# A two-layer vision tower on eight cores: expert loop, two attentions and the quantised last layer reordered, GpSimd's work handed in part to ScalarE

## The diff under test

Six things in one. (1) In both attentions' surroundings dummies are added or moved, and in the first the second group's row sums come ahead of the class products. (2) In the loop most of VectorE's products are merged in pairs, some dummies go, and one fill comes ahead of one second matmul. (3) Behind the loop the residual's matmuls come ahead of the wait for the loop's result. (4) In the second attention both groups' shift and exponential come ahead of the normalisations. (5) The last layer goes group by group; GpSimd adds the bias first and no longer subtracts ROUND from the weights: ScalarE does, with its bias input, as it does for the activations when it copies their fp32 transposes. (6) W1 comes in two transfers of 128 partitions, one of them later, the unused rows filled with zeros.

```diff
-    def vector(self, dve, values_copied, sums_alone=False):
+    def vector(self, dve):
         copy = self.nc.vector.tensor_copy
-        self.shift(dve, 0)
-        self.normalise(dve, 0)
-        dve.wait_ge(values_copied, 1)
-        self.shift(dve, 1)
-        self.normalise(dve, 1)
+        for p in range(GROUPS):
+            self.shift(dve, p)
+        for p in range(GROUPS):
+            self.normalise(dve, p)
         self.copy_sums(dve, copy, 0, 1)
         self.copy_turned(dve, copy, 1, 1)
-        if not sums_alone:
-            self.copy_sums(dve, copy, 1, 1)
-    def scalar(self, act, copy_values, meanwhile=None, sums_alone=False):
+        self.copy_sums(dve, copy, 1, 1)
+    def scalar(self, act, copy_values):
         copy = self.nc.scalar.copy
         self.scalar_exp(act, 0)
+        self.scalar_exp(act, 1)
         copy_values()
         self.copy_turned(act, copy, 0, 0)
         self.copy_turned(act, copy, 0, 1)
-        self.scalar_exp(act, 1)
-        if meanwhile is not None:
-            meanwhile()
         self.copy_sums(act, copy, 0, 0)
         self.copy_turned(act, copy, 1, 0)
         self.copy_sums(act, copy, 1, 0)
-        if sums_alone:
-            self.copy_sums(act, copy, 1, 1)
...
+                def w1_in_turn(h):
+                    sp.dma_start(w1[:, h, :], ins[f"w1_half{h}"]).then_inc(loaded_w1, 16)
+                    sp.wait_ge(loaded_w1, 16 * (h + 1))
                 await_pack(sp, "keys0")
                 in_turn("sums0")
                 in_turn("choice")
-                for j in range(HH):
-                    sp.dma_start(w1[QUAD * j:QUAD * j + R_, :, :], ins["w1_rows"][j]).then_inc(loaded_w1, 16)
-                    if j % 2 == 1:
-                        sp.wait_ge(loaded_w1, 16 * (j + 1))
-                sp.dma_start(w1[R_:128:QUAD, :, :], ins["w1_bias"]).then_inc(loaded_w1, 16)
+                w1_in_turn(0)
                 in_turn("w2")
                 in_turn("experts")
+                w1_in_turn(1)
                 in_turn("ffn")
...
                 attn0.scores(pe, 1)
                 pe.wait_ge(attn0.shifted, 1)
                 values(xnT0, held["wv0"], v0_done, range(PER, IMAGES), SECOND_VBANK)
+                stay_warm(2, 0)
                 attn0.turn(pe, 0, undivided=True)
                 attn0.turn(pe, 1, undivided=True)
                 pe.wait_ge(tables_spread, ROWS_SPREAD)
                 pe.wait_ge(v0_ready, 2)
                 for p in range(GROUPS):
                     attn0.weighted_sums(pe, p)
+                def add_rows(h, p):
+                    nc.tensor.matmul(ps[0:GT, 1 + p, 0:E], ident[0:GT, 0:GT], h[:, p, :], start=True, stop=False)
                 await_pack(pe, "sums0")
                 pe.wait_ge(tables_spread, ALL_SPREAD)
-                row_sums(0)
-                attn0.await_sums(pe, 1)
+                pe.wait_ge(hb0_ready, 1)
+                for p in range(GROUPS):
+                    add_rows(hb0, p)
+                    row_sums(p)
+                stay_warm(1, 7)
                 by_classes(value_classes, UT0[:, :, :].rearrange("p g t -> p (g t)"), VALUE_BANKS, o0_classed)
-                row_sums(1)
-                def add_rows(h, p):
-                    nc.tensor.matmul(ps[0:GT, 1 + p, 0:E], ident[0:GT, 0:GT], h[:, p, :], start=True, stop=False)
+                stay_warm(3, 7)
                 def project_out(p, w, src, done, begun=False):
                     for g in range(HG):
@@ -746,9 +746,6 @@
                                                 stop=g == HG - 1)
                     last.then_inc(done, 1)
-                pe.wait_ge(hb0_ready, 1)
-                for p in range(GROUPS):
-                    add_rows(hb0, p)
                 for p in range(GROUPS):
                     pe.wait_ge(o0_ready, 2 * p + 2)
                     project_out(p, held["wp0"], OT0, out0_done, begun=True)
...
-                pe.wait_ge(loaded_w1, 16 * (HH + 1))
+                pe.wait_ge(loaded_w1, 16)
                 pe.wait_ge(h1_ready, GROUPS)
                 fill(0)
...
                 await_pack(pe, "experts")
                 await_pack(pe, "w2")
-                stay_warm(2, 5)
+                stay_warm(1, 5)
                 fill(1)
                 biases(0)
                 fill(2)
@@ -860,10 +857,11 @@
                 turn_weights(3)
                 second(2)
                 fill(5)
+                pe.wait_ge(loaded_w1, 32)
                 fill(FILLS, 0)
                 fill(FILLS, 1)
+                fill(FILLS + 1)
                 second(3)
-                fill(FILLS + 1)
                 second(4)
                 biases(1)
                 fill(FILLS + 2)
@@ -871,9 +869,9 @@
                 second(5)
                 for f in range(FILLS + 3, 2 * FILLS):
                     fill(f)
-                    if f > FILLS + 3:
+                    if FILLS + 3 < f < 2 * FILLS - 1:
                         pe.wait_ge(s_copied, 1)
-                        stay_warm(3 if f < 2 * FILLS - 1 else 2, SHARES_BANK)
+                        stay_warm(2, SHARES_BANK)
                     second(f - 3)
...
                                                 start=c == columns.start, stop=c == columns.stop - 1)
                     last.then_inc(w_totalled, 1)
+                pe.wait_ge(hb1_ready, 1)
+                for p in range(GROUPS):
+                    add_rows(hb1, p)
+                stay_warm(2, 4)
                 pe.wait_ge(comb_ready, 1)
                 for j in range(2):
                     last = nc.tensor.matmul(ps[0:G_, 0, 0:NT], held["G1"][:, j, :], comb[:, j, :], start=j == 0,
                                             stop=j == 1)
                 last.then_inc(g1_done, 1)
                 total_sizes(0, slice(0, 2))
-                pe.wait_ge(hb1_ready, 1)
-                for p in range(GROUPS):
-                    add_rows(hb1, p)
                 pe.wait_ge(gated_ready, 1)
                 for p in range(GROUPS):
                     nc.tensor.matmul(ps[0:GT, 1 + p, 0:E], gated[:, group(p)], held["G2"][:, :], start=False,
                                      stop=True).then_inc(g2_done, 1)
-                stay_warm(11, 5)
+                stay_warm(8, 5)
...
                 total_sizes(1, slice(2, 3))
-                stay_warm(1, 0)
+                stay_warm(2, 0)
                 pe.wait_ge(q1_ready, 1)
                 pe.wait_ge(k1_ready, 1)
                 attn1.scores(pe, 0)
                 pe.wait_ge(w_scaled, 6)
-                values(xnT2, held["wv1"], v1_done)
+                stay_warm(3, 7)
                 attn1.scores(pe, 1)
                 pe.wait_ge(attn1.shifted, 1)
-                stay_warm(5, attn1.BANK[0] + 3)
+                values(xnT2, held["wv1"], v1_done, bank=SECOND_VBANK)
+                stay_warm(7, 0)
                 attn1.turn(pe, 0)
-                stay_warm(2, attn1.sums_bank(0))
+                stay_warm(2, 2)
                 pe.wait_ge(v1_ready, 1)
                 attn1.weighted_sums(pe, 0)
-                stay_warm(4, 0)
                 attn1.turn(pe, 1)
                 attn1.await_sums(pe, 0)
                 project_out(0, held["wp1"], UT1, out1_done)
@@ -943,29 +942,30 @@
                 project_out(1, held["wp1"], UT1, out1_done)
-                stay_warm(18, 7)
-                for p in range(GROUPS):
+                pe.wait_ge(w_whole, 1)
+                for p in range(GROUPS):
+                    stay_warm((10, 5)[p], 3)
                     pe.wait_ge(x_quantised, p + 1)
                     for a in range(2):
-                        last = nc.tensor.transpose(bank_bf16(EC, 2 + p, 2 * GT)[:, a * GT:(a + 1) * GT],
-                                                   xq[:, p, a * EC:(a + 1) * EC], held["identb"][0:GT, 0:GT])
+                        last = nc.tensor.transpose(ps[0:EC, 3, (2 * p + a) * GT:(2 * p + a + 1) * GT],
+                                                   xq[:, p, a * EC:(a + 1) * EC], ident[0:GT, 0:GT])
                     last.then_inc(x_turned, 1)
-                pe.wait_ge(w_rounded, 3)
-                for p in range(GROUPS):
+                    stay_warm(1, 0)
                     pe.wait_ge(x_copied, p + 1)
                     for n in (1, 0):
                         for a in range(2):
                             last = nc.tensor.matmul(ps[0:GT, 4 + 2 * p + n, :], xqT[p][:, a * GT:(a + 1) * GT],
                                                     w_q[0][:, a, n * FF:(n + 1) * FF], start=a == 0, stop=a == 1)
                         last.then_inc(up_done, 1)
-                stay_warm(20, 3)
-                for p in range(GROUPS):
+                for p in range(GROUPS):
+                    stay_warm((19, 4)[p], 1)
                     pe.wait_ge(y_quantised, p + 1)
                     for a in range(4):
-                        last = nc.tensor.transpose(bank_bf16(128, 2 + p, 4 * GT)[:, a * GT:(a + 1) * GT],
```

(180 more changed lines are left out.)

17 lines of the change are left out of this document (removed).

## The computation

```python
h = tok(x)                                            # 16x16 patches @ W + b
h = h + attn0(layernorm(h))     # 12 heads of 16, relative-position tables on keys and values
h = h + experts(layernorm(h))   # the block of the loop
h = h + attn1(layernorm(h))     # norm_scale/bias, rotary, causal, sinks, output * rezero
h = h + ffn(layernorm(h))       # bitlinear

# experts: 8 sets of 64 experts, 4 chosen by each token in each set
z = einsum('nd,sdr->nsr', xf, P); scores = einsum('nsr,smr->nsm', z, C)
topv, topi = top_k(scores, 4);    w = softmax(topv)
h = gelu(einsum('nsr,nskrh->nskh', z, W1[sidx, topi]) + b1g)
yl = einsum('nskh,nskhr->nskr', h, W2[sidx, topi]) + b2g
comb = einsum('nskr,nsk->nsr', yl, w)
out = gelu(comb @ G1 + g1b) @ G2 + g2b

# ffn
def activation_quant(x):
    scale = 127.0 / max(max(abs(x), axis=-1), 1e-5)
    return clip(round(x * scale), -128, 127) / scale
def weight_quant(w):
    scale = 1.0 / max(mean(abs(w)), 1e-5)
    return clip(round(w * scale), -1, 1) / scale
def bitlinear(x, w, g):
    return einsum('bsd,od->bso', activation_quant(rmsnorm(x, g)), weight_quant(w))
up, gate = split(bitlinear(x, w_in, g_in), 2)         # w_in: 1024 x 192
y = bitlinear(silu(gate) * up, w_out, g_out)          # w_out: 192 x 512
```

## The kernel as it stood

| | us |
|---|---|
| median of 3 runs (118.13 to 123.36) | 118.52 |
| the profiled execution's own time | 117.36 |
| its span on the slowest core (113.1 to 115.5) | 115.5 |
| busy: PE, PE weight loads, DVE, ACT, POOL | 100.1, 68.9, 69.7, 57.3, 32.3 |
| of PE: matmuls of zeros, 101 | 26.7 |
| mean granted TensorE clock, cores | 0.964 to 0.992 |

### Profiler output for the unedited kernel

One profiled execution on the slowest core, in us unless ns is written; L12 is line 12 of the kernel. 1 busy time (PEld: TensorE's weight loads), 2 busy tenths in 40 slices (PEclk: granted clock), 3 DMA queues, 4 the chain that ended last, 5 costly groups with the idle time before them and its releaser, 6 DMA issues.

```text
span 115.5 us, 3487 instructions; the slowest of 8 cores (113.1 to 115.5 us)
## 1 busy us (share of the span) xinstructions
PE 100.1 (87%) x1514; PEld 68.9 (60%) x1514; DVE 69.7 (60%) x175; ACT 57.3 (50%) x109; POOL 32.3 (28%) x52
## 2 busy tenths in 40 slices
PE   5999799785988997989999999797998798959951
PEld 2577599664965654668877657546685275333430
DVE  5003322673396479899997994173558834957871
ACT  5001512754302738787867888436163537458420
POOL 8001785000000029100040000004999995004000
PEclk9999999999599999999999999999999999995997
DMA  3893544480903742857800000000000000000001
GB/s 76 187 282 124 158 117 155 92 97 0 182 6 68 318 120 47 339 244 207 329 0 6 6 0 0 6 0 0 0 6 0 6 3 0 0 0 9 0 0 38
DMA packets 2338, 9.31 MB, mean 81 GB/s; under 512 B 573, under 2 KB 1102, under 8 KB 1870
## 3 DMA queue, kind: packets, MB, share of 16 engines
q1 hardware_dynamic: 2320, 9.08, 28.2%
q10 hardware_dynamic: 2, 0.00, 0.0%
HBM read 8.97 MB, written 0.11 MB: 79 GB/s over the span
## 4 chain that ended last, share of the span: by engine, by line
PE 56%; DVE 16%; POOL 15%; ACT 6%; issue 5%; DVEq 0%; POOLq 0%
PE banks L595 11%; PE banks L789 9%; PE banks L837 6%; PE banks L702 5%; POOL w_in_rounded L1419 5%; PE banks L665 5%; ACT hidden L1043 4%; POOL pack_ffn_f L1410 3%; POOL pack_ffn_f L1415 3%; PE banks L682 3%; PE banks L801 3%; POOL w_out_rounded L1419 2%; PE banks L958 2%; DVE ln_xn L113 2%; DVE OT L1141 1%
## 5 line engine op out<-in xcount | busy, mean ns | idle before, releaser
L595 PE MATMUL banks<-zeros 128*128 128x512 bf16 x101 | 26.7, 404 | 1.2 <-DVE zeros L1115 1.2
L1198 DVE TENSOR_TENSOR hidden<-hidden,weights_by_expert 128x864 f32<-128x864 f32 (+1 forms) x22 | 21.5, 1025 | 1.4 <-ACT hidden L1043 1.2
L1043 ACT ACTIVATE hidden<-banks 128x864 f32<-128x864 f32 (+1 forms) x22 | 18.2, 866 | 4.7 <-PE banks L789 4.4
L595 PEld LDWEIGHTS banks<-zeros 128*128 128x128 bf16 x101 | 9.7, 103 | 12.2 <-issue 2.9
L604 ACT ACT_TABLE_LOAD x10 | 12.8, 1283 | 1.4 <-PEq L1608 1.3
L789 PE MATMUL banks<-z_by_head,w_by_row 17*128 17x144 f32 x256 | 11.9, 300 | 0.6 <-ACT hidden L1043 0.4
L789 PEld LDWEIGHTS banks<-z_by_head,w_by_row 17*128 17x128 f32 x256 | 9.4, 184 | 3.8 <-ACT hidden L1043 2.7
L138 ACT ACTIVATE ln_rstd<-ln_mean_var,pack_first_f 72x1 f32<-72x1 f32 x6 | 1.8, 294 | 16.0 <-DVE ln_mean_var L107 15.9
L837 PE MATMUL banks<-hidden,pack_w_f 128*16 128x144 f32 x256 | 9.6, 287 | 0.0
L1410 POOL TENSOR_SCALAR pack_ffn_f<-pack_ffn_f,w_inverse 128x192 f32<-128x192 f32 (+1 forms) x6 | 3.8, 653 | 20.0 <-DVE w_units L1241 20.0
L103 DVE BATCH_NORM_STATS2 ln_stats<-banks 72x6 f32<-72x192 f32 x6 | 2.1, 355 | 11.0 <-PE banks L665 7.6
(11 more groups left out here) (179 smaller groups left out, 177.1 us busy)
## 6 DMA issues: line engine op xcount, KB each, us to landing
pack_ffn_f<-in_pack_ffn_f_dram SPq DMA_DIRECT2D x1, 1760.0 KB, 7.7
pack_attention_f<-in_pack_attention_f_dram SPq DMA_DIRECT2D x1, 1452.5 KB, 5.9
w_by_row<-in_w_rows_dram SPq DMA_DIRECT2D x4, 256.0 KB
pack_w_f<-in_pack_w_f_dram SPq DMA_DIRECT2D x1, 1024.0 KB, 4.9
pack_sums_f<-in_pack_sums_f_dram SPq DMA_DIRECT2D x1, 656.0 KB, 4.8
pack_qkv_f<-in_pack_qkv_f_dram SPq DMA_DIRECT2D x1, 594.0 KB, 7.7
pack_choice_f<-in_pack_choice_f_dram SPq DMA_DIRECT2D x1, 512.0 KB, 3.4
x_and_tok_w<-in_emb_dram SPq DMA_DIRECT2D x1, 504.0 KB, 6.4
```

The lines of the kernel that those rows point to most:

```text
L595: nc.tensor.matmul(ps[:, bank, :], zeros[:, 0:128], zeros[:, :], start=True, stop=True)
L1043: nc.scalar.activation(hidden[:, at:at + width].rearrange("p (b n) -> p b n", b=banks), ps[:, bank:bank + banks, 0:run], ACT.Gelu_apprx_ta ...
L1198: nc.vector.tensor_tensor(own, own, weights, ALU.mult).then_inc(mult_done, 1)
```

## A guess before measuring

It took TensorE, VectorE and ScalarE to bind up to 72 us, then GpSimd. About 2.1 us gained ahead, a later KT copy, a shorter attention and 0.3 in the last layer gave 117.8 us, range 115.7 to 119.8.

## On the chip

The edit cost 4.1% of the run time.

The changed kernel takes 123.3 us (median; 122.65 to 124.88), the kernel before 118.32 us beside it (117.83 to 123.36). The ratio is 1.041, with a 95% interval of 1.037 to 1.045: slower, outside the forecast range of 115.7 to 119.8 us. In some executions of every kernel the cores of a die run longer at a lower granted clock; the ratios are taken from the others alone. The profiled execution took 123.36 us, its slowest core 121.1 us.

The account below looks back on a forecast made before the run.

Parts of the forecast that it names:

- The blocked copy: Before the second attention: ScalarE's subtraction, waiting for GpSimd, makes the copy of KT start near 84.8 us, not 83.15.
- paid back in the second attention: From the copy of KT, 1.7 us late: interleaved softmaxes need about 11.4 instead of 13.1 us; last layer reached about 96.7, as before.
- side case: Blocked copy costs all it can, merged products starve second matmuls: 119.6 us; over 2% slower also needs lower clock, chance 0.11.
- the sum: Whole kernel: about 2.1 us gained ahead, not all arriving; a span of 115.1 beside 115.5 us, 0.4 to 0.8 us faster.
- The last layer by groups: In the last layer: work by groups overlaps better, but fp32 transposes and three table loads stay; gain 0.3 us.
- Ahead of the second attention: Gains from the second group's shares, the expert loop and behind the loop: about 2.1 us in sum.
- Taking the second group's shares early: Ahead of the class products: 1.52 us removed, less a second product and one dummy put ahead, 0.7 net.
- Behind the loop: Behind the expert loop: residual products move under a wait and three dummies go, 0.7 us gained.
- The loop: In the expert loop: a few dummies and waits for GELU go, against merged VectorE products starting later; gain 0.7 us.

## Looking back

### Why the prediction was wrong

**The main cause** of the loss is the place of one instruction in ScalarE's queue. The subtraction from w_in (2.00 us) stands ahead of the copy of KT, the keys that TensorE needs for the second attention's scores, and waits for GpSimd, which now adds the bias first and so begins later. The copy of KT comes 8.0 us after the copies of h2, before 4.3. With that one subtraction moved between the two exponentials, and all else of the change kept, the kernel took 118.13 us, ratio 0.9955 (0.9912 to 0.9998), in place of 1.041 (1.037 to 1.045). That a queue waits behind its first unready instruction is what the trace shows: ScalarE idles 4.77 us for GpSimd, and the copy starts 3.4 us after the product that it reads is done. The Trainium skill's page "PSUM — Partial Sum Buffer", section "Engine vs sequencer instructions", says it in a line, "ScalarE/VectorE/GpSimdE queues are strict FIFO", and the trace agrees.

**The blocked copy was foreseen, and sized.** The prediction had GpSimd's chain as 0.96, 2.21 and 2.14 us (measured 1.00, 2.21, 2.14), the subtraction as 2.0 to 2.3 us (2.00), and by its figures the copy of KT 8.0 us after the start of the copies of h2 (8.0).

**The step that failed was that this would be paid back in the second attention.** From the copy of KT to the last layer the prediction has 11.9 us in place of 13.7, for the interleaved softmaxes. The changed kernel took 15.1 (median of the cores), since TensorE idles 3.5 us for KT and then has the lower clock: 0.58 and 0.50 in 85 to 95 us on core 0, 1.2 GHz for the most part where the kernel before has 2.4. The prediction named "a lower clock" only in its side case, with no term in the sum. With TensorE's gap filled by 14 more dummies, and the wait kept, the stretch took 11.6 us and the ratio fell from 1.041 to 1.019 (1.009 to 1.028), about 2.7 us of a 118.3 us kernel; the wait is the other half. The Trainium skill's "TensorE: Matmul & The Clock Gate", section "What's actually happening", has the gate at half rate for an idle TensorE; with 3.5 us of idle time the rows agree, and with the gap at 0.46 us the clock stayed at 1.00.

**The reason given for that term was wrong too, so that 11.6 comes near 11.9 is luck.** In the kernel before, the first group's output product is ready 11.2 us after the copy of KT starts, and VectorE waits until 13.65 for GpSimd's addition of the bias. With the gap filled the product is ready at 10.6. So the interleaving, with all else that was changed in the attention, brings 0.7 us; the rest comes from the addition, which no longer ends the wait. VectorE gives 1.0 us of it back, as its queue has a copy of the second group's sums ahead of the first group's product.

**The last layer by groups was forecast 0.3 us shorter and is 1.1 longer:** 17.7 us from its first instruction on VectorE, before a median of 16.7. With the old order put back beside the moved subtraction it is 16.4 us, and the kernel took 117.17 us, ratio 0.983 (0.974 to 0.992). Against that run, VectorE quantises the second group's values 0.6 us later: small steps of 72x1 no longer serve both groups at once (0.19 us for each, in VectorE's queue), and the second group's gain is now GpSimd's (1.27 us, of which VectorE waits 0.80). Behind that, dummies hold the last transposes 0.66 us where the old order has 0.06. The sum has none of these; how much each costs by itself was not tried.

**Ahead of the second attention, 2.1 us were forecast and 0.6 came.** Taking the second group's shares early brought 1.2 us (from the first division to the next norm 2.1 us, before 3.3), but with more work put ahead of the class products these start 1.2 us later (medians, 29.0 and 27.8), which takes it back. Behind the loop 0.9 us came, forecast 0.7. The loop was to gain 0.7 and lost 0.5 (26.1 to 26.6 us, medians). The merged product waits for two GELUs and takes 1.95 us; with the products one by one the loop took 25.1 to 25.6 us on six of eight cores. This and the clock in the loop are what the term missed.

**The sum.** Stretch by stretch, the forecast had 2.1 us less ahead, 3.7 more to KT, 1.7 less in the attention and 0.3 less in the last layer. Measured, in medians of the cores, were 0.6 less, 3.7 more, 1.4 more and 1.1 more, in sum 5.6 us more. The forecast missed by 1.5 us ahead, 3.1 in the attention and 1.4 in the last layer, and by nothing in the wait for KT. That adds up to 6.0 us, the distance between the slowest core's span of 115.1 us that it gave and the measured 121.1.

### What to carry to other kernels

When work is handed to another engine, ask what stands behind it in that engine's queue. Here a 2 us instruction cost about 0.8 us in a place where its operand is ready, and 3.4 us ahead of a critical copy, and then as much again on most cores through the clock. Price every new idle gap of TensorE twice, once for the wait and once for the stretch behind it at the lower clock; filling the gap shows which of the two it is. Before crediting a gain to a reordered stretch, look at which wait ends it: here it was another engine's addition. And when a chain is split by groups, look at what stands ahead of the second group: small steps, the slowest engine's share and dummies placed for the old timing.

### What the runs showed that was not expected

TensorE's clock also fell inside the expert loop, where TensorE looks busy. In the kernel before, the granted clock was 1.00 in 45 to 70 us on all eight cores of the profiled execution; with the changed loop, core 0 had 0.85 and 0.81 in 55 to 65 us at 4.95 and 4.93 us busy in 5:

```profile
55.00:60.00 5.00, 4.95 (x96) 3.78 (x92) 3.85 (x3) 4.03 (x7) 2.22 (x1) 0.85 0.02 4
60.00:65.00 5.00, 4.93 (x128) 3.30 (x116) 2.63 (x3) 2.11 (x3) 0.00 (x0) 0.81 0.01 3
```

Its loop took 27.8 us, where cores at 1.00 throughout took 25.8 to 26.7. Some cores have it in each run of the changed loop, others not, and with VectorE's products one by one two cores still have it, so the merged products are not needed for it. On some cores TensorE's matmuls come late by 0.6 to 0.8 us in the loop with nothing to wait for in the profile. These are cores 4, 6 and 7 of the changed kernel, which kept 1.00; cores 0 and 1, where the clock fell, have 0.3 us of this or none. So this idle time did not bring the fall. The changed loop has fewer dummies and another order of matmuls; which of these brings it was not tried and stays open.
